# Second layer: four ScalarE Identity activations in place of four VectorE tensor_scalar operations for the normalised rows

## The chip, the cores and the metric

The kernel runs on one core of a Trainium2 chip. A core has five engines with queues of their own that meet only at semaphores: TensorE (PE in the rows, PEld its weight loads), VectorE (DVE), ScalarE (ACT), GpSimd (POOL) and SyncE (SP), which here only starts DMAs. The metric is the device time of one execution in microseconds (us).

## What is computed

Two layers act on 4 x 1024 tokens of width 128. Each layer normalises the rows, computes an attention branch `s` and a feed-forward branch, and adds their gated product to the tokens:

```
x = L0_attn_x
xn = _layernorm(x);  s = attention(xn);            g = silu(mixture_of_experts(xn));  x = x + s * g
xn = _layernorm(x);  s = deformable_attention(xn); g = silu(lora_feed_forward(xn));   x = x + s * g

def _layernorm(x, axis=-1, eps=1e-05):
    m = jnp.mean(x, axis=axis, keepdims=True)
    v = jnp.var(x, axis=axis, keepdims=True)
    return (x - m) / jnp.sqrt(v + eps)
```

The change concerns the second `_layernorm`. Its input is the sum `x + s * g` of the first layer, called the mixed rows here.

## The kernel before

The 4096 tokens are 32 tiles of 128 rows, and the second layer takes them in eight chunks `c` of `GROUP = 4` tiles (`c = 2*b + k`; chunks 0, 1, 6 and 7 are written out, 2 to 5 run in a loop over `b`). Every engine has its own hand-written program with a function `chunk`; within an engine the order is that of the code, and semaphores tie the engines together. The stages overlap by one chunk: while chunk `c` is in its feed-forward part, the rows of chunk `c + 1` are mixed, normalised and turned.

The mixed rows of chunk `c + 1` go this way. POOL adds `gs` to the tokens (`mix_x`, L469). VectorE takes moments of the four tiles (`mixed_stats`: `bn_stats` L1131, `bn_aggr` L1139, into `mv[0]`). POOL makes `rstd[0]` with an add and a power (`deviation`, L420 and L421). VectorE normalises the four tiles, one `tensor_scalar` each, into `xn2` (the buffer `xn_stage[0]`) at L1145. TensorE transposes them (`xn_turn`, L975), ScalarE copies the result out as `xT` (`xT_out`, L665), and TensorE multiplies it with the weights of the points and of the LoRA branch (`project`, L996 and L1001).

Around it, in one loop turn:

- **VectorE**: `outputs(c-1)` (L1448, L1450), `mixed_stats(c+1)`, `lora_parts(c)` (L1412, L1414), `ratio(c-2)` (L1455), `mixed_norm(c+1)` (L1145), `sample_weights` for the last rows (a product L1422, a pair sum L1426), `hidden_sum` (four of L1441), `gate(c+2)` (L1321), `sum_points` (L1434), then `token_parts` and `point_weights` of the next chunk (L1354 to L1404).
- **POOL**: `mix_x(c+1)` L469, `gated(c+2)` L463, `deviation(c+1)`, its own share of `sample_weights(c)` in two parts (product L478 and pair sum L482, twice), `finish` (L495), `product(c-1)` (L489). In chunks 0 and 1 eight indirect DMAs that gather rows (L448) follow.
- **ScalarE**: the last part of `hats(c)` (six distances L679, then L688), in even chunks `row_values_out` L704, then `relu1(c)` (four of L727), `xT_out(c+1)` L665, `ff_tanhs` (four of L734 with a scale per partition, then L739), `gate_tanhs` L661, `loraT_out` L710 and the exponentials, distances and hats of the next chunk.
- **TensorE**: `feed_in` (L1043), `feed_first` (L1048), `xn_turn(c+1)` (L975), `feed_second` (L1054, which waits for `relu1`), `project(c+1)`, `feed_out` (L1070, which waits for `hidden_sum`), `sums_turn` (L1063), `sample` (L1079).

The first chunk's rows are normalised earlier, in the last steps of the first layer's attention (`attention(ATT1, ...)`), where a table `beside` names what an engine does after step `p`. VectorE had `mixed_stats(0)` after step 5 and `mixed_norm(0)` after step 6; ScalarE had `xT_out(0)` after step 6.

## Time and profile before

| what | us |
|---|---|
| time of a run, median of 3 (lowest to highest) | 461.19 (460.44 to 461.26) |
| profiled execution, first to last instruction (its span) | 460.3 |
| VectorE busy | 357.6 (78%) |
| TensorE matmuls busy | 379.4 (82%) |
| ScalarE busy | 261.0 (57%) |
| POOL busy | 192.0 (42%) |
| second layer's chunks 2 to 5, one each (start of L1145 to the next) | 26.5, 28.1, 26.5, 27.7 |

The profile gives the profiled execution's span and no longer time for it; the median of the runs is 0.9 us above this span. Busy shares are averages over two layers with different limits, so a step of the second layer is read in its own stretch: first the chain of work that ended last, then the timeline of each engine in one chunk. In a timeline row the first number is the start, the second the time from the start of the first to the end of the last of the merged instructions; an instruction that is held counts as running while it is held.

### The profile page before, as it was taken

The page shows a single profiled execution, that of the slowest core. Times are in us where ns is not written, and L with a number is a line of the kernel's source. Part 1 is how long each engine was busy: PE and PEld are TensorE (multiplying, and loading weights), DVE is VectorE, ACT ScalarE, POOL GpSimd, SP SyncE. Part 2 cuts the span into 40 slices and gives each one's busy share as a digit, 9 for nine tenths or more (in the row PEclk, how much of TensorE's full clock was granted, in tenths as well). Part 3 has the DMA queues.
Part 4 walks back from the last instruction along what each step waited for, and adds up shares of the span by engine and source line. Part 5 has one row for each costly group of instructions (what it writes and reads, how often), then busy time and mean ns, then how long its engine had stood idle before and what let it go on. Part 6 is the DMA issues. An engine that isn't in the chain of part 4 may idle for free.

```text
span 460.3 us, 8439 instructions
## 1 busy us (share of the span) xinstructions
PE 379.4 (82%) x2201; PEld 282.7 (61%) x2202; DVE 357.6 (78%) x937; ACT 261.0 (57%) x578; POOL 192.0 (42%) x166
## 2 busy tenths in 40 slices
PE   0558989999889999999577886969978697897974
PEld 0456667777689999987443552826537373563734
DVE  2475788778666666676668699999999999999973
ACT  1556656766634434447236477674937658394862
POOL 1332001777600000005774847795442846427271
PEclk9979999999999999999977898998989899898998
DMA  8981000111122222211010100100000000000001
GB/s 235 418 239 36 1 1 1 51 46 46 46 64 68 68 68 64 68 35 31 24 46 0 30 18 1 40 6 26 0 23 2 20 3 0 23 0 23 2 23 46
DMA packets 28857, 22.34 MB, mean 49 GB/s; under 512 B 2849, under 2 KB 27042, under 8 KB 28578
## 3 DMA queue, kind: packets, MB, share of 16 engines
q1 hardware_dynamic: 24768, 12.33, 9.3%
q10 hardware_dynamic: 2018, 5.55, 3.3%
q0 software_dynamic: 2048, 4.20, 3.1%
q8 instruction: 9, 0.15, 0.1%
q14 instruction: 14, 0.11, 0.1%
HBM read 12.76 MB, written 9.31 MB: 48 GB/s over the span
## 4 chain that ended last, share of the span: by engine, by line
PE 34%; DVE 29%; POOL 13%; issue 11%; DMA 6%; ACT 5%; DVEq 1%; SPq 1%; POOLq 0%; ACTq 0%
DVE xn_stage L1145 10%; PE psum L934 8%; PE psum L926 8%; POOL xs_sorted L442 7%; PE psum L1054 5%; DMA x_tok<-in_x 5%; POOL fc_sb L448 3%; ACT xn_tok L679 2%; DVE xn_tok L1422 2%; PE psum L1070 2%; DVE stats L1131 1%; PE psum L843 1%; PE psum L975 1%; DVE xnT L1426 1%; DVE projT_sb L1441 1%
## 5 line engine op out<-in xcount | busy, mean ns | idle before, releaser
L448 POOL DMA_INDIRECT fc_sb<-ys_sorted,slot x32 | 33.8, 1055 | 94.6 <-DMA ys_sorted<-ys 85.7
L1145 DVE TENSOR_SCALAR xn_stage<-x_tok,mv,rstd 128x128 f32 (+1 forms) x64 | 59.7, 984 | 7.0 <-POOL rstd L421 6.4
L442 POOL DMA_INDIRECT xs_sorted<-xn_tok,slot x32 | 35.4, 1107 | 50.4 <-DVE slot L1221 40.9
L934 PE MATMUL psum<-projT_sb,hT 128*128 x312 | 42.2, 278 | 0.8 <-ACT ys L643 0.8
L926 PE MATMUL psum<-xsT,hidden 128*128 128x128 f32 x312 | 41.9, 278 | 0.5 <-DVE xsT L1277 0.5
L601 ACT ACTIVATE score<-score,nmax 128x1024 f32<-128x1024 f32 (+7 forms) x32 | 24.8, 774 | 26.9 <-DVE nmax L1235 25.8
L867 PE MATMUL psum<-v_tok,probT 128*128 (+1 forms) x288 | 38.6, 279 | 1.7 <-DVE s_tok L1247 1.5
L926 PEld LDWEIGHTS psum<-xsT,hidden 128*128 128x128 f32 x312 | 37.8, 192 | 1.9 <-issue 0.9
L934 PEld LDWEIGHTS psum<-projT_sb,hT 128*128 128x128 f32 x312 | 37.9, 192 | 1.5 <-issue 1.4
L1054 PE MATMUL psum<-xnT,loraB_sb 128*128 128x512 f32 x64 | 38.7, 761 | 0.0
L867 PEld LDWEIGHTS psum<-v_tok,probT 128*128 128x128 f32 x288 | 34.6, 191 | 4.5 <-DVE s_tok L1247 2.5
L843 PE MATMUL psum<-xnT,qT 128*128 (+4 forms) x96 | 36.5, 489 | 0.4 <-ACT qT L568 0.4
L643 ACT ACTIVATE ys<-psum 128x128 f32<-128x128 f32 x39 | 10.8, 277 | 43.9 <-PE psum L934 43.9
L1070 PE MATMUL psum<-woT_sb,projT_sb 128*128 128x128 f32 x256 | 31.4, 276 | 2.7 <-DVE projT_sb L1441 2.7
L1070 PEld LDWEIGHTS psum<-woT_sb,projT_sb 128*128 128x128 f32 x256 | 30.1, 192 | 5.5 <-DVE projT_sb L1441 3.6
L420 POOL TENSOR_SCALAR rstd<-mv 128x4 f32<-128x4 f32 x16 | 4.4, 274 | 68.6 <-DVE mv L1139 68.6
L1290 DVE COPY hidden<-fc_sb 128x512 f32 x39 | 16.6, 426 | 21.0 <-issue 21.0
L1048 PE MATMUL psum<-score,loraB_sb 128*128 128x512 f32 x64 | 30.7, 624 | 0.7 <-DVE score L1412 0.7
L975 PE MATMUL psum<-cst,xn_stage 128*128 128x128 f32 x32 | 7.3, 369 | 28.1 <-DVE xn_stage L1145 28.1
L1043 PE MATMUL psum<-xnT,wiT_sb 128*128 128x512 f32 x64 | 29.4, 600 | 0.0
L1234 DVE CUSTOM_DVE_ANT_0 score<-score,hidden 128x1024 f32<-128x1024 f32 (+7 forms) x32 | 24.3, 759 | 6.2 <-DVE hidden L1232 6.2
L1283 DVE TENSOR_SCALAR h_relu<-psum 128x512 f32<-128x512 f32 x39 | 26.6, 683 | 1.6 <-PE psum L926 1.6
(182 smaller groups left out, 931.2 us busy)
## 6 DMA issues: line engine op xcount, KB each, us to landing
xs_sorted<-zeros SPq DMA_DIRECT2D x1, 2496.0 KB, 11.2
xs<-xs_sorted SPq DMA_DIRECT2D x39, 64.0 KB, 1.9
ys_sorted<-ys SPq DMA_DIRECT2D x39, 64.0 KB, 1.6
x_tok<-in_x SPq DMA_DIRECT2D x4, 512.0 KB, 14.8
fc_sb<-in_fc ACTq DMA_DIRECT2D x1, 2048.0 KB, 11.5
projT_sb<-in_projT ACTq DMA_DIRECT2D x1, 2048.0 KB, 16.3
out<-probT SPq DMA_DIRECT2D x4, 256.0 KB, 2.3
out<-score SPq DMA_DIRECT2D x4, 256.0 KB, 2.3
```

Source lines behind the costliest of these rows:

```text
L442: pool.indirect_dma_start(out=xs_dram, out_offset=bass.IndirectOffsetOnAxis(ap=slot[:, i:i + 1], axis=0), in_=xn_tok[:, i, :], in_offset=N ...
L448: pool.indirect_dma_start(out=g_tok[:, i, :], out_offset=None, in_=ys_dram, in_offset=bass.IndirectOffsetOnAxis(ap=slot[:, i:i + 1], axis= ...
L843: ins = pe.matmul(score_banks(p)[:, k:k + w], qT[p % 2][:, :], xnT[:, bass.ds(b * SEQ + k, w)], start=True, stop=True)
L867: ins = pe.matmul(tile_of(bank[7], 0), tile_of(probT[p % 2], k), token_tile(v_tok, BT * b + k), start=(k == 0), stop=(k == j))
L926: ins = pe.matmul(tile_of(bank[2 + u % 2], k), tile_of(fc_stage[u % 2], k), xsT[u % 2][:, :], start=True, stop=True)
L934: ins = pe.matmul(tile_of(bank[6 + u % 2], 0), tile_of(hT[u % 2], k), projT_sb[:, bass.ds(at + k * D, D)], start=(k == 0), stop=(k == HB - 1))
L1043: pe.matmul(bank[f], tile_of(wiT_sb, f), xT, start=True, stop=False, skip_group_check=True)
L1048: pe.matmul(bank[f], tile_of(loraB_sb, f), lora1T, start=False, stop=True, skip_group_check=True).then_inc(inter1_done, 1)
L1054: pe.matmul(bank[f], tile_of(loraB_sb, f), lora21T, start=False, stop=True, skip_group_check=True).then_inc(inter2_done, 1)
L1070: ins = pe.matmul(tile_of(bank[0], t), tile_of(hsum[f], t), woT_sb[:, f, :], start=(f == 0), stop=(f == FB - 1))
L1145: ins = dve.tensor_scalar(normed[:, t, :], row_tile(t), mv[u][:, t, 0:1], rstd[u][:, t:t + 1], ALU.subtract, ALU.mult)
L1283: dve.tensor_scalar(h_relu[u % 2][:, :], bank[2 + u % 2], 0.0, None, ALU.max).then_inc(h_ready, 1)
```

## The change

The four `tensor_scalar` operations of `mixed_norm` on VectorE, which compute `(x - mean) * rstd`, are gone. In their place VectorE computes one column per tile, `shift = -mean * rstd` (one `scalar_tensor_tensor` of 128 x 4 with two inputs in SBUF), and ScalarE runs four Identity activations `rstd * x + shift` of 128 x 128 each, scale and bias both a column per partition. A semaphore `shift_ready` leads from one to the other, and `xn2_ready` now comes from ScalarE. On ScalarE the four stand ahead of `relu1(c)` in a chunk, and in the attention's last steps after step 5.

```diff
+        shift = sb("shift", [P, GROUP])
...
+            def mixed_norm(c):
+
+                if not isinstance(c, int) or c:
+                    act.wait_ge(xn2_turned, c)
+                act.wait_ge(shift_ready, c + 1)
+                for t in range(GROUP):
+                    ins = act.activation(xn2[:, t, :], token_tile(x_tok, GROUP * c + t), ACT.Identity,
+                                         bias=shift[:, t:t + 1], scale=rstd[0][:, t:t + 1])
+                ins.then_inc(xn2_ready, 1)
...
-            attention(ATT1, False, {2: lambda: gate_tanhs(0), 6: lambda: xT_out(0)})
+            attention(ATT1, False, {2: lambda: gate_tanhs(0), 5: lambda: mixed_norm(0), 6: lambda: xT_out(0)})
...
+                if last < 2:
+                    mixed_norm(c + 1)
                 relu1(c)
                 if last < 2:
                     xT_out(c + 1)
...
-            def mixed_norm(c):
-                if not isinstance(c, int) or c:
-                    dve.wait_ge(xn2_turned, c)
+            def mixed_shift(c):
+
+                if not isinstance(c, int) or c:
+                    dve.wait_ge(xn2_ready, c)
                 dve.wait_ge(rstd_ready, GROUPS + c + 1)
-                normalise(x_tile(c), xn2, 0, GROUP).then_inc(xn2_ready, 1)
...
+                dve.scalar_tensor_tensor(shift[:, :], mv[0][:, :, 0], -1.0, rstd[0][:, :], ALU.mult, ALU.mult).then_inc(shift_ready, 1)
...
-            attention(ATT1, False, {3: lambda: gate(0), 5: lambda: mixed_stats(0), 6: lambda: mixed_norm(0)})
+            attention(ATT1, False, {3: lambda: gate(0), 5: lambda: mixed_stats(0), 6: lambda: mixed_shift(0)})
...
                 if last < 2:
-                    mixed_norm(c + 1)
+                    mixed_shift(c + 1)
                 if not first:
                     sample_weights(c, k)
```

VectorE's program in the loop, second chunk of a turn, before:

```order
L1455 SCALAR_TENSOR_TENSOR xnT<-probT,xnT 128x512
L1332 REGISTER_ALU
L1145 TENSOR_SCALAR xn_stage<-x_tok,mv,rstd 128x128 x4
L1421 REGISTER_ALU
L1422 TENSOR_TENSOR xn_tok<-xn_tok,score 128x1536
```

And with the change (lines behind the edits have other numbers: 1469 is `ratio`, 1436 the product of `sample_weights`):

```order
L1469 SCALAR_TENSOR_TENSOR xnT<-probT,xnT 128x512
L1346 REGISTER_ALU
L1347 SCALAR_TENSOR_TENSOR shift<-mv,rstd 128x4
L1435 REGISTER_ALU
L1436 TENSOR_TENSOR xn_tok<-xn_tok,score 128x1536
```

One small instruction stands where four stood; nothing else of VectorE moves.

ScalarE's program at the attention's last two steps, before (L606 copies the turned probabilities out, L665 is `xT_out(0)`):

```order
L606 ACTIVATE probT<-psum 128x384
L601 ACTIVATE score,ssum<-score,nmax 128x512
L606 ACTIVATE probT<-psum 128x512 x2
L665 ACTIVATE xnT<-psum 128x512
L661 ACTIVATE xnT_stage<-fc_sb 128x512
```

And with the change:

```order
L607 ACTIVATE probT<-psum 128x384
L602 ACTIVATE score,ssum<-score,nmax 128x512
L607 ACTIVATE probT<-psum 128x512
L670 ACTIVATE xn_stage<-x_tok,shift,rstd 128x128 x4
L607 ACTIVATE probT<-psum 128x512
L676 ACTIVATE xnT<-psum 128x512
L662 ACTIVATE xnT_stage<-fc_sb 128x512
```

The last copy of probabilities, which the last attention step of TensorE needs, now stands behind the four activations. In a chunk of the loop the four stand in the same way between the last L699 (L688 before, `hats`) and the first L738 (L727 before, `relu1`).

## Rows read from the trace of the kernel before

**Rows 1.** The chain that ended last, by line, from 300 to 425 us.

```profile
by line: DVE xn_stage L1145 25.2%; issue 15.7%; PE psum L1054 11.3%; DVE xn_tok L1422 4.4%; DVE stats L1131 3.2%; DVE xnT L1426 3.1%; DVE score L1362 3.1%; DVE projT_sb L1441 2.8%; DVE xnT L1414 2.7%; ACT xn_tok L679 2.5%; PE psum L975 2.5%
```

**Rows 2.** Groups by line, VectorE, first layer (0 to 60 us): busy us, mean ns.

```profile
L1145 DVE TENSOR_SCALAR xn_stage<-x_tok,mv,rstd 128x128 f32 x24 | 7.0, 335 | 3.4 <-POOL rstd L421 2.9 <-PE psum L799 0.5
```

**Rows 3.** Timeline of VectorE in chunk 5: start us, us, instruction.

```profile
384.82 6.92 DVE L1145 TENSOR_SCALAR xn_stage<-x_tok,mv,rstd 128x128 f32 x4
391.67 2.84 DVE L1422 TENSOR_TENSOR xn_tok<-xn_tok,score 128x1536 f32<-128x1536 f32 x1
394.54 1.93 DVE L1426 TENSOR_TENSOR xnT<-xn_tok 128x768 f32<-128x768 f32 x1
396.40 2.71 DVE L1441 SCALAR_TENSOR_TENSOR projT_sb<-psum,neg_bi,projT_sb 128x512 f32<-128x512 f32 x4
399.04 0.67 DVE L1321 SCALAR_TENSOR_TENSOR xnT_stage<-xnT_stage 128x512 f32<-128x512 f32 x1
```

**Rows 4.** Timeline of POOL in the same chunk 5.

```profile
384.65 2.48 POOL L478 TENSOR_TENSOR xn_tok<-xn_tok,score 128x1024 f32<-128x1024 f32 x1
387.21 1.04 POOL L482 TENSOR_TENSOR xnT<-xn_tok 128x512 f32<-128x512 f32 x1
388.21 2.34 POOL L478 TENSOR_TENSOR xn_tok<-xn_tok,score 128x1024 f32<-128x1024 f32 x1
390.63 1.04 POOL L482 TENSOR_TENSOR xnT<-xn_tok 128x512 f32<-128x512 f32 x1
391.62 1.27 POOL L495 TENSOR_TENSOR score<-xnT,x_tok 128x512 f32<-128x512 f32 x1
394.39 1.27 POOL L489 TENSOR_TENSOR xnT<-probT 128x512 f32<-128x512 f32 x1 [1.50 <-issue]
```

**Rows 5.** Timeline of POOL in chunk 7, where no rows are normalised.

```profile
441.61 2.79 POOL L495 TENSOR_TENSOR score<-xnT,x_tok 128x512 f32<-128x512 f32 x1
```

**Rows 6.** Timeline of VectorE after chunk 5's L469 on POOL: a small two-input operation.

```profile
401.07 0.82 DVE L1357 TENSOR_TENSOR gl<-gl,gmax 128x32 f32<-128x32 f32 x1
```

**Rows 7.** Timeline of ScalarE in chunk 5.

```profile
385.86 1.48 ACT L688 ACTIVATE xn_tok<-xn_tok 128x1536 f32<-128x1536 f32 x1
387.25 2.40 ACT L727 ACTIVATE projT_sb<-psum,cols 128x512 f32<-128x512 f32 x4
392.99 1.27 ACT L734 ACTIVATE probT<-probT,val_sum 128x128 f32<-128x128 f32 x4
```

**Rows 8.** Timeline of TensorE in chunk 5; in brackets its idle time before.

```profile
391.81 0.66 PE L975 MATMUL psum<-cst,xn_stage 128*128 128x128 f32 x4 [3.30 <-DVE xn_stage L1145]
392.30 5.30 PE L1054 MATMUL psum<-xnT,loraB_sb 128*128 128x512 f32 x8
```

**Rows 9.** Timeline of VectorE in the even chunk 4.

```profile
358.32 6.92 DVE L1145 TENSOR_SCALAR xn_stage<-x_tok,mv,rstd 128x128 f32 x4
368.03 0.96 DVE L1426 TENSOR_TENSOR xnT<-v_tok 128x768 f32<-128x768 f32 x1
371.70 0.68 DVE L1321 SCALAR_TENSOR_TENSOR xnT_stage<-xnT_stage 128x512 f32<-128x512 f32 x1
```

**Rows 10.** Timelines of VectorE and TensorE at the end of the first layer's attention.

```profile
227.99 2.09 DVE L1145 TENSOR_SCALAR xn_stage<-x_tok,mv,rstd 128x128 f32<-128x128 f32 x4 [1.17 <-POOL rstd L421]
226.88 1.16 PE L867 MATMUL psum<-v_tok,probT 128*128 128x128 f32 x8 [1.50 <-DVE s_tok L1247]
```

**Rows 11.** Timelines of VectorE and POOL in chunks 0 and 1 and at chunk 2's start.

```profile
238.98 1.87 DVE L1385 TENSOR_TENSOR chosen<-cst,top_f 128x32 f32<-128x32 f32 x1
249.21 6.04 DVE L1145 TENSOR_SCALAR xn_stage<-x_tok,mv,rstd 128x128 f32<-128x128 f32 x4
261.80 1.75 DVE L1422 TENSOR_TENSOR v_tok<-v_tok,score 128x1536 f32<-128x1536 f32 x1
286.92 1.28 POOL L489 TENSOR_TENSOR xnT<-probT 128x512 f32<-128x512 f32 x1 [3.12 <-ACT probT L734]
300.58 0.87 DVE L1131 BATCH_NORM_STATS2 stats<-x_tok 128x6 f32 x4 [0.77 <-POOL x_tok L469]
```

More of the change, by code:

```diff
@@ L284, in build @@
         waits_passed = sem("waits_passed")
-        var_ready, rstd_ready = sem("var_ready"), sem("rstd_ready")
+        var_ready, rstd_ready, shift_ready = sem("var_ready"), sem("rstd_ready"), sem("shift_ready")
         gs_gated, x_mixed, chosen_ready, val_ready = sem("gs_gated"), sem("x_mixed"), sem("chosen_ready"), sem("val_ready")
```

## The prediction, made before the changed kernel ran

> **What bounds the kernel now.** I read the chain that ended last first, then the timelines of one chunk engine by engine. In chunks 2 to 5 a quarter of the chain is the very group that the change removes [rows 1]. The reader should then ask why: the same operation on the same shape takes 335 ns on average in the first layer [rows 2], yet four take 6.92 us in chunk 5 [rows 3], where 4 x 0.335 = 1.34 would do. Beside it POOL runs L478, L482, L478, L482 from 384.65 to 391.67 [rows 4]. Each of the four ends at the end of one POOL instruction, and the next POOL instruction starts in that moment. So the two engines take turns, one instruction each, and VectorE pays the length of POOL's. About 6.92 - 1.34 = 5.6 us a chunk is waiting, not work.
>
> The second thing to see is that this isn't peculiar to `tensor_scalar`. L1422, with two inputs in SBUF, is issued at 391.67 while L495 runs until 392.89, and takes 2.84: 1.22 of waiting and 1.62 of work [rows 3, 4]. L1426 takes 1.93 beside POOL's L489 [rows 3, 4] and 0.96 where nothing is beside it [rows 9]. It holds the other way too: L495 takes 1.27 [rows 4] but 2.79 in chunk 7 [rows 5]. A tiny operation waits as well: L1357 on 32 columns takes 0.82 [rows 6]. L1441, one input of which is in PSUM, keeps its pace of 2.71 for four [rows 3].
>
> The Trainium skill says this as a rule (SBUF — State Buffer, SBUF: two separate sides): VectorE and GpSimd share one pair of ports as an exclusive lock, for VectorE operations in a two-port mode or with two inputs in SBUF, and whoever starts first keeps it for its whole instruction. By that rule the removed stall is not POOL's fault alone but a toll on any such operation, and the trace agrees (2.84 against 1.62 for L1422).
>
> **The change part by part, in chunk 5.** *Removed:* 6.92 us of VectorE. *Added on VectorE:* the shift, 128 x 4 with two inputs in SBUF. It is issued where the first L1145 was, at 384.82, 0.17 after POOL's L478 began [rows 3, 4]. Its own length is under the 0.82 of L1357; the wait is the question. Bounds: 0.2 if it slips past, 2.4 if it is held to the end of L478 at 387.13. I take 2.4, because L1357 on 32 columns was held [rows 6]. The shift is ready at 387.2.
>
> *Added on ScalarE:* four Identity activations. The nearest row is L734, same shape with a scale per partition, 1.27 for four [rows 7]; the upper bound is L727, four times as many columns with a bias per partition, 2.40. I take 1.6, near L734 and a little more for the second column. They start when `hats` ends, at 385.86 + 1.48 = 387.34 [rows 7], so here the shift's wait costs them nothing, and end at 388.95. `relu1`, which ran at 387.25, follows until 391.35. TensorE turns the rows at 389.0 instead of 391.81 [rows 8], 2.8 earlier, and ends that at 389.65; `feed_second` needs the first relu (389.6), then 5.30 as now [rows 8], ending at 395.0 instead of 397.6.
>
> *What VectorE then meets:* `sample_weights` moves forward into the stretch in which POOL does its own. With strict turns: L482 runs 387.2 to 388.25; L1422 works 388.25 to 389.85; POOL's second L478 (2.34) has been waiting and runs to 392.2; L1426 works to 393.05 (0.82 of its 0.96 once the wait is over); L482 runs to 394.1, L495 to 395.35, L489 to 396.65. The four L1441 run from 393.05 to 395.75 (2.71); `feed_second` is just in time, so its lateness behind `relu1` is covered by L1426's wait, and without that cover it would cost up to 1 us. L1321 (two inputs in SBUF) comes at 395.7 into L489 and is held to 396.65, ending at 397.25 instead of 399.71. **Gain in chunk 5: 2.46 us.** Of 5.6 us of waiting, L1422, L1426 and L1321 take back most: the waits pass to the next operations of the same kind. Behind L1321 the order and the waits are those of before, and everything downstream (`sum_points`, token parts, TensorE's turns of the sums) hangs on VectorE, so it follows.
>
> *Even chunks.* In chunk 4 L1426 wasn't held (0.96), so L1321 ended 371.70 + 0.68 - 358.32 = 14.06 after the start of L1145, against 14.89 in chunk 5 [rows 3, 9]. The walk above gives 397.25 - 384.82 = 12.4 in both, so an even chunk gains 14.06 - 12.4 = 1.66. POOL's rows in even chunks are the same within 0.02, except that L489 comes later.
>
> *The first layer's end.* Here the four L1145 took only 2.09, held once [rows 10]. Now the shift is held as the first of them was (to about 229.3), the activations end at 230.9, the last copy of probabilities, which stands behind them on ScalarE, ends 0.6 later, and only then does TensorE's last mixing step (1.16, at 226.88 before [rows 10]) run, and the turn behind it. It ends at about 233.9 instead of 231.25: 2.6 lost. But the token parts of chunk 0 then run into POOL's tokens anyway: L1385 takes 1.87 [rows 11] for work that needs 0.2, since POOL holds the ports there at a time set by its gathers. About 2 of the 2.6 fall into such waits; 0.6 stays, between 0 and 2.6.
>
> *Chunks 0 and 1.* In chunk 0 the rows were done at 249.21 + 6.04 = 255.25 [rows 11]; now the shift finds POOL not yet started, the activations end near 251.5 (with the 0.6 in it), and relu, `xT_out` and the `hats` behind them on ScalarE (about 2.4 + 0.6 + 4.0) let L1422 start near 258.5 instead of 261.80 [rows 11]: 3.3 earlier. About 1.2 goes back where VectorE now runs into POOL's mixing and gating behind the gathers, an estimate from one POOL instruction of 1.27. In chunk 1 VectorE ends up waiting for POOL's `mix_x` (0.77 at L1131 [rows 11]), which stands behind L489 and eight gathers; L489 comes only 0.7 earlier there, since POOL's share is now held by L1422. Together 3.3 - 1.2 + 0.7 = 2.8, say 2.7, between 0 and 5.
>
> **Sum:** 2.7 (up to chunk 1) + 2 x 2.46 (chunks 3, 5) + 3 x 1.66 (chunks 2, 4, 6) = 12.6 us. Chunk 7 has no step to gain. The profiled span is 460.3, so 447.7; with the 0.9 by which the median of the runs lies above it, **448.6 us**.
>
> **A rule against the change.** By engine time alone the move isn't a saving: 1.34 on VectorE unheld [rows 2] against 1.27 to 2.40 on ScalarE. The Trainium skill says so too (ScalarE: Activation LUTs, Rules for kernel authors): adds and multiplies belong on VectorE, not on ScalarE. By that price the eight sets on the chain would cost 8 x 0.3 = 2.4 more, 462.7 to 463.6; that is a rival, with 0.03, since in rows 3 the operation costs 6.92, not 1.34.
>
> **The rivals.**
> 1. *The shift slips past POOL* (4 columns against the 32 of L1357). Then L1422 waits for L478 once, works until 388.75, L1426 ends at 390.6 after one L482, and `hidden_sum` waits for TensorE, ending near 394.1. Some 4.2 a chunk: 5 x 4.2 + 2.7 = 23.7, **437.5**. Against it: L1357. Chance 0.10.
> 2. *ScalarE in series.* `relu1` now stands behind a wait for VectorE, and `feed_second` behind `relu1`; if the activations take 2.4 and more, or the turns leave L1321 behind both L495 and L489 in full, a chunk gains about 1: **454**. Chance 0.15.
> 3. *All of the toll passes on, and the loss at the first layer's end stays.* Every POOL instruction of `sample_weights`, L495 and L489 passes ahead of one VectorE operation; the place is L1422 to L1321. It decides from the point where L1321 ends 14.9 us after the shift is issued, as before; then only the 2.6 of the first layer's end is left: **463.8**, slower. For it: POOL has 2.48 + 1.04 + 2.34 + 1.04 + 1.27 + 1.27 = 9.4 us of holding to hand out. Against it: L1441 takes none of it. Chance 0.06.
> 4. *No change* within 0.2%, by a mixture of 2 and 3: 0.03.
>
> **How the numbers follow.** The forecast has 0.63, rivals 0.10, 0.15, 0.06, 0.03, and the rule 0.03. 0.2%, about 0.9 us, is what a measurement of this kernel can tell from no change. Faster: 0.63 + 0.10 + 0.15 = 0.88; same 0.03; slower 0.09. The range runs from rival 1 (437) to a little above rival 2 (456); it leaves out 0.12 and the edges. It takes in the bounds of the early chunks (0 to 5 in place of 2.7) and of the shift.
>
> **What would show it.** The period of chunks 2 to 5 should fall by 1.7 and 2.5 in turn (26.5, 28.1, 26.5, 27.7 before). The shift should last about 2.4 beside L478; L1422 about 2.6 and L1426 about 3.1, both behind POOL; four activations 1.6; TensorE's idle time before the turn under 1 us instead of 3.30; the last step of the first layer's attention some 4 us later. I'd be wrong if the shift takes 0.2, if `relu1` or `feed_second` becomes what `hidden_sum` waits for, or if Identity costs far more than L734.

## The result and the profile after

| | before | after |
|---|---|---|
| time, median (lowest to highest), us | 461.23 (460.44 to 462.91), 4 runs | 449.50 (446.45 to 451.33), 4 runs |
| ratio, 95% interval | | 0.9735 (0.9681 to 0.9788) |
| span of the profiled execution, us | 460.3 | 448.6 |

A second set of six runs of the changed kernel, beside new runs of the kernel before, gave 447.81 us and the ratio 0.9728 (0.9668 to 0.9788) to these. The prediction was 448.6.

The first line of the page, with the busy time of each engine, shows where the work went, but not yet why the time fell.

```profile
PE 376.3 (84%) x2201; PEld 283.7 (63%) x2202; DVE 335.3 (75%) x913; ACT 272.8 (61%) x610; POOL 204.2 (46%) x166
```

VectorE is busy 22.3 us less than before (357.6), ScalarE 11.8 more (261.0) and POOL 12.2 more (192.0), although POOL has no work more: what is held counts as busy, so a part of the waiting has gone over to POOL. The chain that ended last, from 300 to 425 us, says the same from the other side:

```profile
by line: issue 15.5%; ACT xn_tok L690 8.2%; DVE score L1448 6.7%; ACT xn_tok L699 5.7%; DVE shift L1347 5.6%; PE psum L1083 5.1%; DVE xnT L1440 4.3%; DVE xn_tok L1436 3.8%; DVE projT_sb L1455 3.8%; DVE score L1376 3.8%; ACT projT_sb L738 3.
```

Where one group had 25.2% [rows 1], the shift has 5.6%; the other groups at the head are `hats` on ScalarE (L690, L699), `sum_points` (L1448) and `feed_out` (L1083). TensorE's second feed-forward product, 11.3% before, is no longer among the first.

**Chunk 5**, which answers to [rows 3, 4, 7, 8]; columns as there (L1347 is the shift, L1436 and L1440 `sample_weights`, L1455 `hidden_sum`, L1334 `gate`). VectorE:

```profile
378.62 2.33 DVE L1347 SCALAR_TENSOR_TENSOR shift<-mv,rstd 128x4 f32<-128x4 f32 x1
381.30 2.36 DVE L1436 TENSOR_TENSOR xn_tok<-xn_tok,score 128x1536 f32<-128x1536 f32 x1 [0.35 <-ACT xn_tok L699]
383.69 3.00 DVE L1440 TENSOR_TENSOR xnT<-xn_tok 128x768 f32<-128x768 f32 x1
386.62 2.71 DVE L1455 SCALAR_TENSOR_TENSOR projT_sb<-psum,neg_bi,projT_sb 128x512 f32<-128x512 f32 x4
389.25 1.48 DVE L1334 SCALAR_TENSOR_TENSOR xnT_stage<-xnT_stage 128x512 f32<-128x512 f32 x1
```

POOL in the same stretch:

```profile
378.45 2.48 POOL L479 TENSOR_TENSOR xn_tok<-xn_tok,score 128x1024 f32<-128x1024 f32 x1
381.00 1.04 POOL L483 TENSOR_TENSOR xnT<-xn_tok 128x512 f32<-128x512 f32 x1
382.00 3.88 POOL L479 TENSOR_TENSOR xn_tok<-xn_tok,score 128x1024 f32<-128x1024 f32 x1
385.96 1.63 POOL L483 TENSOR_TENSOR xnT<-xn_tok 128x512 f32<-128x512 f32 x1
```

ScalarE and TensorE there:

```profile
381.17 1.63 ACT L670 ACTIVATE xn_stage<-x_tok,shift,rstd 128x128 f32 x4
...
382.86 0.66 PE L988 MATMUL psum<-cst,xn_stage 128*128 128x128 f32 x4 [0.37 <-ACT xn_stage L670]
383.43 3.70 PE L1067 MATMUL psum<-xnT,loraB_sb 128*128 128x512 f32 x8
```

Read the ends against the starts of the other engine. The shift, four columns, ends when POOL's L479 ends (380.93). L1436 waits for L483 (to 382.04) and works to 383.66. POOL's next L479 is issued at 382.00, but takes 3.88 in place of 2.34: 1.6 of that is L1436 working. L1440 then waits for L479 (385.88). The toll of [rows 3], the waits behind POOL's instructions, has been spread over the shift, L1436, L1440 and L1334, and POOL pays its part. `gate` ends at 390.73, 12.11 us after the shift began, against 14.89 before.

**By stretches**, from the start of one chunk's `mixed_stats` (the first L1144, before L1131) to the next, called a step below; the last column is the profile of the second set of runs:

| stretch | before | after | after, second set |
|---|---|---|---|
| start of chunk 0's statistics | 224.99 | 226.26 | 226.8 |
| from there to 300.58 (chunks 0 and 1) | 75.59 | 72.75 | 72.9 |
| chunk 2 | 26.54 | 25.49 | 24.38 |
| chunk 3 | 28.10 | 25.52 | 25.66 |
| chunk 4 | 26.52 | 25.52 | 24.60 |
| chunk 5 | 27.69 | 25.00 | 25.00 |
| chunks 6 and 7, to the end | 50.87 | 48.06 | 46.9 |

The 1.3 us of the first line lie ahead of the first changed instruction; between the two profiles of the changed kernel it differs by 0.5. **Chunk 4** shows what both even chunks do in this profile. VectorE first, then POOL, then TensorE behind the first half of `feed_out`, and the wait that it causes:

```profile
353.12 2.33 DVE L1347 SCALAR_TENSOR_TENSOR shift<-mv,rstd 128x4 f32<-128x4 f32 x1
355.37 1.75 DVE L1436 TENSOR_TENSOR v_tok<-v_tok,score 128x1536 f32<-128x1536 f32 x1
...
359.03 3.33 DVE L1455 SCALAR_TENSOR_TENSOR projT_sb<-psum,neg_bi,projT_sb 128x512 f32<-128x512 f32 x4 [0.20 <-PE psum L1067]
...
362.48 1.51 DVE L1334 SCALAR_TENSOR_TENSOR xnT_stage<-xnT_stage 128x512 f32<-128x512 f32 x1
363.91 2.15 DVE L1448 TENSOR_TENSOR score<-xnT 128x896 f32<-128x896 f32 x1
...
355.51 2.51 POOL L483 TENSOR_TENSOR xnT<-v_tok 128x512 f32<-128x512 f32 x1
...
368.16 1.09 PE L1076 MATMUL psum<-cst,score 128*112 128x128 f32 x8 [2.60 <-DVE score L1376]
369.08 3.30 PE L1083 MATMUL psum<-woT_sb,projT_sb 128*128 128x128 f32 x16
...
374.93 0.69 DVE L1464 SCALAR_TENSOR_TENSOR probT<-psum,row_bias 128x512 f32<-128x512 f32 x1 [1.03 <-PE psum L1092]
```

Here L1436 follows the shift without a gap and keeps POOL out: L483 takes 2.51 in place of 1.04. `gate` ends 10.87 after the shift's start, 3.2 earlier than the 14.06 before. Then it is given back: L1448 is held by POOL's L490 (2.15 where 1.08 is its length), and TensorE, idle for 2.60, does the second half of `feed_out` in 3.30 at a granted clock of 0.55 (the share of TensorE's full clock that the profile records), where the same line takes 1.95 elsewhere; VectorE waits 1.03 for what stands behind it. `hidden_sum` (L1455) waits 0.20 for `feed_second` (L1067) and then goes at TensorE's pace, 3.33 where four of them alone take 2.71.

In the second set's profile chunk 2 runs like this but for the last wait, while chunk 4 runs like chunk 5. VectorE and POOL there:

```profile
355.45 2.38 DVE L1436 TENSOR_TENSOR v_tok<-v_tok,score 128x1536 f32<-128x1536 f32 x1 [0.34 <-ACT v_tok L699]
...
363.44 1.49 DVE L1334 SCALAR_TENSOR_TENSOR xnT_stage<-xnT_stage 128x512 f32<-128x512 f32 x1
...
355.18 1.04 POOL L483 TENSOR_TENSOR xnT<-v_tok 128x512 f32<-128x512 f32 x1
```

Here `hats` (L699) ends a little after the shift, L1436 waits 0.34 for it, and POOL's L483 goes first. `gate` ends 12.13 after the shift's start (352.80), and nothing is given back behind it. In chunks 1 to 6 of the two profiles it is the same each time: where `hats` is done before the shift ends, L1436 goes first and L483 takes 2.51 (seven times); where L1436 waits 0.23 to 0.35 for `hats`, POOL goes first and L483 takes 1.04 (five times).

### The profile page after: what moved, and what is told of

It is laid out like the page before. It is cut to its first block, busy times and chain, and to the rows that moved or that the text cites. A ratio compares the mean times of both kernels' runs of the same rounds, so it can differ in the third digit from the quotient of the medians.

```text
span 448.6 us, 8464 instructions
## 1 busy us (share of the span) xinstructions
PE 376.3 (84%) x2201; PEld 283.7 (63%) x2202; DVE 335.3 (75%) x913; ACT 272.8 (61%) x610; POOL 204.2 (46%) x166
## 4 chain that ended last, share of the span: by engine, by line
PE 33%; DVE 26%; POOL 13%; issue 11%; ACT 11%; DMA 6%; DVEq 1%; SPq 1%; ACTq 0%; POOLq 0%
PE psum L939 8%; PE psum L947 8%; POOL xs_sorted L443 8%; DMA x_tok<-in_x 5%; ACT xn_tok L690 3%; PE psum L880 2%; PE psum L1083 2%; DVE score L1448 2%; DVE score L1247 2%; ACT xn_tok L699 2%; PE psum L856 2%; DVE shift L1347 2%; DVE xn_tok L1436 2%; POOL fc_sb L449 2%; DVE xnT L1440 2%
## 5 line engine op out<-in xcount | busy, mean ns | idle before, releaser
L880 PE MATMUL psum<-v_tok,probT 128*128 (+1 forms) x288 | 40.2, 287 | 3.3 <-ACT probT L607 3.1
L880 PEld LDWEIGHTS psum<-v_tok,probT 128*128 128x128 f32 x288 | 36.4, 200 | 5.9 <-issue 4.2
L939 PEld LDWEIGHTS psum<-xsT,hidden 128*128 128x128 f32 x312 | 39.1, 197 | 1.5 <-issue 1.3
L1083 PE MATMUL psum<-woT_sb,projT_sb 128*128 128x128 f32 x256 | 34.3, 292 | 2.7 <-DVE projT_sb L1455 2.7
L1083 PEld LDWEIGHTS psum<-woT_sb,projT_sb 128*128 128x128 f32 x256 | 32.7, 206 | 5.5 <-DVE projT_sb L1455 3.6
L1247 DVE CUSTOM_DVE_ANT_0 score<-score,hidden 128x1024 f32<-128x1024 f32 (+7 forms) x32 | 27.1, 847 | 6.2 <-DVE hidden L1245 6.2
L1056 PE MATMUL psum<-xnT,wiT_sb 128*128 128x512 f32 x64 | 31.1, 628 | 0.0
L867 PE MATMUL psum<-cst,score 128*128 128x128 f32 x144 | 22.3, 283 | 8.7 <-ACT score L602 8.5
L1067 PE MATMUL psum<-xnT,loraB_sb 128*128 128x512 f32 x64 | 29.4, 602 | 0.0
L867 PEld LDWEIGHTS psum<-cst,score 128*128 128x128 f32 x144 | 16.5, 143 | 19.2 <-ACT score L602 13.0
```

The source lines that it names most:

```text
L867: ins = pe.transpose(tile_of(turn_bank(p, k // 4), k % 4), tile_of(score[p % 4], k), ident)
L880: ins = pe.matmul(tile_of(bank[7], 0), tile_of(probT[p % 2], k), token_tile(v_tok, BT * b + k), start=(k == 0), stop=(k == j))
L939: ins = pe.matmul(tile_of(bank[2 + u % 2], k), tile_of(fc_stage[u % 2], k), xsT[u % 2][:, :], start=True, stop=True)
L1056: pe.matmul(bank[f], tile_of(wiT_sb, f), xT, start=True, stop=False, skip_group_check=True)
L1067: pe.matmul(bank[f], tile_of(loraB_sb, f), lora21T, start=False, stop=True, skip_group_check=True).then_inc(inter2_done, 1)
L1083: ins = pe.matmul(tile_of(bank[0], t), tile_of(hsum[f], t), woT_sb[:, f, :], start=(f == 0), stop=(f == FB - 1))
```

## The experiments

### Is it the toll, or VectorE's work?

Both kernels with POOL's share of `sample_weights` cut to 16 columns of each product and four of each pair sum, so that most of the weighting of these rows is left out:

```diff
-                steps.link(pool.tensor_tensor(rows_of.rearrange("p (r m) -> p r m", m=M), rows_of.rearrange("p (r m) -> p r m", m=M),
-                                              over(weight, last - first), ALU.mult))
+                steps.link(pool.tensor_tensor(rows_of[:, 0:16], rows_of[:, 0:16], weight[:, 0:16], ALU.mult))
...
-                pool.tensor_tensor(pair_rows(first, last), pairs(rows_of, 0), pairs(rows_of, 1), ALU.add).then_inc(pool_pairs_ready, 1)
+                pool.tensor_tensor(pair_rows(first, last)[:, 0:4, :], pairs(rows_of, 0)[:, 0:4, :], pairs(rows_of, 1)[:, 0:4], ALU.add).then_inc(pool_pairs_ready, 1)
```

> The kernel before with POOL's share of sample_weights cut to 16 columns of each product and 4 of each pair sum, so most of the sampling weights of rows 0 to 7 are left out; every semaphore stays. POOL then hardly holds the shared port beside the normalisation. Theory (port): the four tensor_scalar operations take about 1.4 instead of 6.92 us, L1422 is held less, so some 5 to 7 us a chunk go in chunks 0 to 6: 415 to 432 us. Rival (VectorE's work counts, not the port): the four take what they took, 455 us or more.

> The changed kernel with the same cut of POOL's share of sample_weights (same part left out). Theory (port): the shift takes about 0.2 us, L1436 and L1440 are not held, and the change is worth little or nothing once POOL is out of the way: within 4 us of the cut kernel before, to either side (1.4 us a chunk of VectorE's work saved, 1.6 us of ScalarE's added in front of relu1). Rival (less work on VectorE): still 10 us or more faster than the cut kernel before.

Measured: the kernel before so cut 422.09 us, ratio 0.9139 (0.9035 to 0.9244); the changed one 428.85, 0.9286 (0.9199 to 0.9372). Without POOL's work the change loses 6.8 us by the medians of two runs each (419.27 and 424.90 against 427.38 and 430.31); the intervals overlap a little. One chunk of VectorE in each, the cut kernel before (L1144) first, then the cut changed kernel:

```profile
333.81 1.11 DVE L1144 TENSOR_SCALAR xn_stage<-x_tok,mv,rstd 128x128 f32 x4
335.62 2.13 DVE L1421 TENSOR_TENSOR v_tok<-v_tok,score 128x1536 f32<-128x1536 f32 x1 [0.70 <-ACT v_tok L687]
```

```profile
342.41 0.18 DVE L1346 SCALAR_TENSOR_TENSOR shift<-mv,rstd 128x4 f32<-128x4 f32 x1
343.97 2.35 DVE L1435 TENSOR_TENSOR v_tok<-v_tok,score 128x1536 f32<-128x1536 f32 x1 [1.39 <-ACT v_tok L698]
```

With little POOL work the four normalisations take 1.11 us instead of 6.92, and the shift 0.18 instead of 2.33. The time that the shift frees becomes a longer wait for ScalarE, which is the later engine there and now has 1.6 more. So where POOL leaves the ports free, less work on VectorE gains nothing: the rival, 10 us or more faster even so, falls, and the change pays only beside POOL's instructions. How the gain divides there the pair can't say, since in the cut kernels ScalarE is the later engine. By the rows of chunk 5, `gate` comes 2.78 earlier (14.89 - 12.11); VectorE's own work fell by about 1.2 of that, an estimate (1.34 for four normalisations [rows 2], 0.18 for the shift alone), and the rest is less waiting. The size missed: 6.8 is more than the 4 that the theory allowed, and the spans differ by 11.0. Of these 4.9 lie in the first step: TensorE's last mixing step comes 2.5 later there (232.05 against 229.55), behind the activations on ScalarE, and `project` takes 3.03 at a granted clock of 0.50 against 1.62 at 1.00. The rest is 0.6 to 1.3 us in five of the six other steps and 0.7 behind them.

### The toll goes by instructions

The kernel before with each normalisation in two parts, 126 columns written as 3 x 42 and 2 columns. It was meant to bring the operation into a form that keeps off the port.

```diff
-                normalise(x_tile(c), xn2, 0, GROUP).then_inc(xn2_ready, 1)
+                for t in range(GROUP):
+                    row = x_tile(c)(t)
+                    dve.tensor_scalar(xn2[:, t, 0:126], row[:, 0:126].rearrange("p (a b) -> p a b", a=3), mv[0][:, t, 0:1],
+                                      rstd[0][:, t:t + 1], ALU.subtract, ALU.mult)
+                    ins = dve.tensor_scalar(xn2[:, t, 126:128], row[:, 126:128], mv[0][:, t, 0:1], rstd[0][:, t:t + 1],
+                                            ALU.subtract, ALU.mult)
+                ins.then_inc(xn2_ready, 1)
```

> The kernel before, with the four normalising tensor_scalar operations of the second layer kept on VectorE, but each cut into 126 + 2 columns, the 126 read as 3 x 42 and written as 126, so that input and output differ in shape and VectorE should read and write through one port each. No work leaves VectorE; it gets four more instructions a chunk. Theory (the removed 6.92 us were turns at a port shared with POOL): the eight instructions of a chunk are no longer held, take 2.0 to 2.8 us in all, and most of the change's gain appears: 446 to 454 us. Rival (the gain comes from giving VectorE less work): nothing gained, 460 to 465 us, as there is more work on VectorE, not less. If the operations are still held beside POOL, the form still uses both ports, and the run tells nothing.

Measured: 478.43 us, ratio 1.0342 (1.0269 to 1.0416). VectorE in chunk 5:

```profile
398.96 2.39 DVE L1335 TENSOR_SCALAR xn_stage<-x_tok,mv,rstd 128x126 f32 x1
401.27 1.13 DVE L1337 TENSOR_SCALAR xn_stage<-x_tok,mv,rstd 128x2 f32 x1
402.32 2.44 DVE L1335 TENSOR_SCALAR xn_stage<-x_tok,mv,rstd 128x126 f32 x1
404.68 1.14 DVE L1337 TENSOR_SCALAR xn_stage<-x_tok,mv,rstd 128x2 f32 x1
405.74 1.36 DVE L1335 TENSOR_SCALAR xn_stage<-x_tok,mv,rstd 128x126 f32 x1
407.02 0.28 DVE L1337 TENSOR_SCALAR xn_stage<-x_tok,mv,rstd 128x2 f32 x1
```

Both parts are held, so the run says nothing on a form that would slip past. It shows something else: five instructions wait for POOL's five in turn, and the two-column one pays 1.13 where it takes 0.28 once POOL has stopped. The toll here is one POOL instruction for each instruction of VectorE, for 2 columns as for 126: eight instructions took 8.8 us where four took 6.92.

### Who inherits the shift's wait?

The changed kernel with the shift made on POOL, in two small operations behind `rstd`, and gone from VectorE:

```diff
+                    steps.link(pool.tensor_tensor(shift[:, :], mv[u][:, :, 0], rstd[u][:, :], ALU.mult))
+                    alone(pool, waits_passed)
+                    pool.tensor_scalar(shift[:, :], shift[:, :], -1.0, None, ALU.mult).then_inc(shift_ready, 1)
...
-                dve.scalar_tensor_tensor(shift[:, :], mv[0][:, :, 0], -1.0, rstd[0][:, :], ALU.mult, ALU.mult).then_inc(shift_ready, 1)
```

> The changed kernel with the shift computed on POOL by two operations on four columns behind rstd, and none of it left on VectorE. Theory (the wait belongs to whichever VectorE operation with two SBUF inputs comes next): the 2.33 us of the shift don't come off. In odd chunks the product of the sample weights waits for ScalarE's hats until 381.3 as now, gain 0; in even chunks the activations start 0.7 earlier, gain up to 0.8. POOL has 0.4 to 1.2 us more in a chunk. Together 447 to 450 us. Rival (the shift's wait is a cost of its own that nobody inherits): 2 us a chunk come off, 437 to 441 us.

Measured: 448.07 us, ratio 0.9688 (0.9553 to 0.9822). The rival (437 to 441) falls; the time is in the theory's range, but its parts aren't. VectorE's chunk 4:

```profile
356.18 2.63 DVE L1440 TENSOR_TENSOR v_tok<-v_tok,score 128x1536 f32<-128x1536 f32 x1 [1.81 <-ACT v_tok L706]
358.85 1.68 DVE L1444 TENSOR_TENSOR xnT<-v_tok 128x768 f32<-128x768 f32 x1
```

Where the shift was held for 2.33, VectorE now waits 1.81 for `hats` on ScalarE and 0.9 in the product behind it (2.63 against 1.75), held by POOL. Most of the wait is inherited, but not all: chunks 2 to 5 take 24.90, 24.29, 23.71 and 24.04, 0.5 more in the first and 0.9 to 1.4 less in the others than the second set of the changed kernel. In the steps before, POOL's extra operations stand ahead of its tokens and gathers, while VectorE's shift had hardly been held for the first two sets of rows (0.37 and 0.16): they are 1.1, 0.8 and 1.3 longer (22.15, 27.21, 26.66 against 21.09, 26.39, 25.40). The two balance.

### The order on ScalarE

`relu1` ahead of the Identity activations in the chunks:

```diff
+                relu1(c)
                 if last < 2:
                     mixed_norm(c + 1)
-                relu1(c)
                 if last < 2:
                     xT_out(c + 1)
```

> The changed kernel with ScalarE's relu of the feed-forward part ahead of the four Identity activations in the chunks. Theory (in odd chunks the turn of the rows and the second feed-forward product lie on TensorE's path, and the turn stands ahead of that product): the activations end up to 2.4 us later, the turn with them, and the second product behind it; it costs 1 to 2 us in a chunk, 455 to 463 us. Rival (hidden_sum stands behind the held sample weights anyway, which cover it): within 1 us of 449.5.

Measured: 456.20 us, ratio 0.9873 (0.9745 to 1.0002). The total fits the theory, the place doesn't. The steps of chunks 2 to 4 are 24.66, 25.53 and 24.68, within 0.3 of the second set's: the rival is right there. The loss is 1.0 and 2.6 in the two steps before them (246.68 to 302.01), 1.5 in chunk 5, and 4.9 behind it. TensorE in chunks 4 and 6 of this run:

```profile
360.98 0.66 PE L988 MATMUL psum<-cst,xn_stage 128*128 128x128 f32 x4 [2.61 <-ACT xn_stage L670]
361.47 3.60 PE L1067 MATMUL psum<-xnT,loraB_sb 128*128 128x512 f32 x8
...
412.66 0.66 PE L988 MATMUL psum<-cst,xn_stage 128*128 128x128 f32 x4 [2.61 <-ACT xn_stage L670]
413.16 5.29 PE L1067 MATMUL psum<-xnT,loraB_sb 128*128 128x512 f32 x8
```

TensorE is idle for 2.61 ahead of the turn in both. In one the product behind it takes 3.60 at a granted clock of 1.00, in the other 5.29 at 0.68. In the loop's chunk 4 the later turn alone costs nothing, then, while a lower clock can follow the longer idle time. How much of the whole loss is that clock isn't shown: in chunk 6 the turn itself also comes 2.1 later after the statistics than in the second set (9.29 against 7.21).

### Is the lower clock what the even chunks give back?

Products of 128 x 128 whose results nobody reads, put into TensorE's idle time behind the first half of `feed_out`: sixteen in every chunk but the first, then ten in the loop's even chunks alone (the edit shown).

```diff
                 feed_out(c, 0, GROUP if first else GROUP // 2)
+                for t in range(fill):
+                    pe.matmul(tile_of(bank[1], t % 4), tile_of(hsum[0], t % 4), woT_sb[:, 0, :], start=True, stop=True)
                 sums_turn(b, k, last)
```

> The changed kernel with 16 idle 128 x 128 products on TensorE behind the first half of feed_out (into a PSUM bank that is free there, result unused), in every chunk but the first. They fill TensorE's wait of some 2.5 us for VectorE's L1376. In chunks 2 and 4 the second half of feed_out takes 3.30 us instead of 1.95 behind that wait, and VectorE's L1464 then waits 1.03 us for the sampling products. Theory (TensorE's lower clock after the idle time takes back about 1 us in those chunks): the second half takes 1.9 to 2.0 everywhere, the wait at L1464 goes, 2 to 4 us gained against the changed kernel: ratio to before 0.965 to 0.970. Rival (the clock doesn't matter, VectorE sets the pace): no gain or 1 to 2 us lost, ratio 0.973 to 0.980.

> The changed kernel with ten extra products of 128x128 on TensorE (results unused) in the 2.6 us in which it has nothing to do behind the first half of feed_out, in chunks 2 and 4 alone. Theory (that idle time is followed by a lower granted clock, and the slower second half of feed_out makes VectorE wait 1.0 us): the steps of chunks 2 and 4 go from 25.5 to 24.6 us and nothing else moves, 447.8 us (447 to 448.5). Rival (the clock was not what made VectorE wait, or the products delay the turn of the sums): 449.5 to 451.

Measured: sixteen 453.57 us, ratio 0.9821 (0.9756 to 0.9885), slower than the changed kernel by their times, though the intervals just overlap; ten 449.26, 0.9736 (0.9628 to 0.9844), the same. With sixteen, chunk 4's TensorE reads:

```profile
365.44 3.74 PE L1109 MATMUL psum<-woT_sb,projT_sb 128*128 128x128 f32 x32
...
369.89 1.95 PE L1083 MATMUL psum<-woT_sb,projT_sb 128*128 128x128 f32 x16
```

Each product shows as two matmuls (x32), so sixteen last 3.74 and overfill the gap. The second half of `feed_out` keeps 1.95, and chunks 2 and 4 take 24.65; but in chunks 6 and 7 the filling stands on TensorE's path (from 399.75 to the end 53.0 against 48.06). With ten the steps of chunks 2 and 4 are 24.41 and 24.60, as the theory has it, and still the run decides nothing, for the unchanged kernel's second set had 24.38 and 24.60 with no filling at all. The two profiles of that one kernel answer the question by themselves. Chunk 2's TensorE in the first:

```profile
317.13 1.08 PE L1076 MATMUL psum<-cst,score 128*112 128x128 f32 x8 [2.57 <-DVE score L1376]
318.05 3.45 PE L1083 MATMUL psum<-woT_sb,projT_sb 128*128 128x128 f32 x16
```

and in the second set:

```profile
317.77 1.08 PE L1076 MATMUL psum<-cst,score 128*112 128x128 f32 x8 [2.57 <-DVE score L1376]
318.69 1.95 PE L1083 MATMUL psum<-woT_sb,projT_sb 128*128 128x128 f32 x16
```

The same program and the same 2.57 of idle time; the granted clock behind it is 0.53 in one and 1.00 in the other, and the chunk is 1.1 longer where it fell. In the second set's chunk 4 it didn't fall either, but that chunk also ran in another order (above).

### The end of the first layer, and a kernel with both edits

ScalarE's first `mixed_norm` behind the last copy of probabilities, which it had been holding up:

```diff
-            attention(ATT1, False, {2: lambda: gate_tanhs(0), 5: lambda: mixed_norm(0), 6: lambda: xT_out(0)})
+            attention(ATT1, False, {2: lambda: gate_tanhs(0), 6: lambda: (mixed_norm(0), xT_out(0))})
```

> The changed kernel with ScalarE's four Identity activations of the first chunk moved behind the last copy of the attention's probabilities. Theory (that copy stood behind the activations, which wait for the shift until 230.5 us, so TensorE's last mixing step came at 232.8): the last mixing step runs some 4 us earlier, the turn of the rows starts near 232.3 instead of 234.5, and the token parts of the first chunk get ahead of POOL's sum of tokens at 240.8, so the second chunk's statistics come 2.5 to 3.5 us earlier than 247.1; of that 1 to 3.5 us reach the end: 446 to 448.5 us. Rival: POOL's gathers set the early chunks whatever comes ahead of them, the second chunk's rows are no earlier at its end, and the time stays at 449.5 (449 to 450).

Measured: 449.63 us, ratio 0.9738 (0.9620 to 0.9857): no change. The steps as far as they concern the edit came as expected (the turn of the rows at 232.02 instead of 234.53), but the second statistics only 0.4 earlier (246.64). What stands between is `project`, a line that takes 1.62 in the changed kernel's first profile (granted clock 0.99) and 3.04 here (0.50), and VectorE's `chosen` met POOL's L470 again (1.13 for 0.19 of work). Up to 436 us the run was still 1.4 ahead; then the last stage took it back. TensorE there, the two halves of `feed_out` and the turn of the sums between them, after the edit:

```profile
434.71 2.46 PE L1083 MATMUL psum<-woT_sb,projT_sb 128*128 128x128 f32 x16 [2.71 <-DVE projT_sb L1455]
436.97 1.92 PE L1076 MATMUL psum<-cst,score 128*112 128x128 f32 x8
438.68 2.40 PE L1083 MATMUL psum<-woT_sb,projT_sb 128*128 128x128 f32 x16
```

The granted clock of the middle one is 0.50. In the changed kernel the three take 2.05, 1.04 and 1.95, at 1.00, behind 2.72 of idle time. So the rival's time came, though not by its reason: the rows were earlier, and the last stage lost it. The last runs joined what the others had shown: the early edit; the shift on POOL only from the fourth chunk's rows on, where it is held; and, in one of two kernels, ten products in the last chunk's idle time. The unchanged kernel ran beside them (its second set, above).

```diff
-                    deviation(GROUPS + c + 1)
+                    deviation(GROUPS + c + 1, shifted=not first and not (isinstance(b, int) and b == 0))
...
+                for t in range(10 if last else 0):
+                    pe.matmul(tile_of(bank[5], t % 4), woT_sb[:, t % 4, :], woT_sb[:, 0, :], start=True, stop=True)
                 feed_out(c, 0, GROUP if first else GROUP // 2)
...
+                if not isinstance(c, int) or c > 2:
+                    return
                 if not isinstance(c, int) or c:
                     dve.wait_ge(xn2_ready, c)
```

> The changed kernel once more, unchanged, as the measure for the two others on the same chip. Expected 449.5 us (446.5 to 451.5), ratio 0.970 to 0.978 to the kernel before.

> The changed kernel with two edits: the first chunk's Identity activations behind the last copy of probabilities, and from the fourth chunk's rows on the shift made on POOL; the first three shifts stay on VectorE, where the first two ran unheld. By the steps of the two runs that had one edit each: the third chunk starts at 272.2, the fourth at 297.6, then steps of 24.9, 24.3, 23.7 and 24.0 us to 394.5, and 48.1 to 49.9 us from there: 442.6 to 444.4 for the span and some 0.9 more for the median, 443.5 to 445.3, ratio to the unchanged kernel of this call 0.986 to 0.991. Rival: what is gained early goes into TensorE's lower clock in the last chunk, as it did with the first edit alone: 447 to 449.5.

> The same, with ten extra products on TensorE (results unused) in the last chunk, in the 2.4 to 2.7 us in which it waits for hidden_sum. Theory (the granted clock of the last stage fell behind that idle time: 0.57 between 436 and 440 us in the two runs with one edit, 1.00 with the changed kernel): the two halves of feed_out and the turn of the sums come back to 2.0, 1.04 and 1.95 us, the last chunk from its statistics to the end is 48.1 us, 1.5 less than in the run with the first edit alone. Rival: the clock of that stage falls or doesn't fall without regard to this idle time, and the two kernels are equal within 0.5 us.

| kernel | median (lowest to highest) of 6 runs, us | ratio to before, 95% |
|---|---|---|
| the changed kernel | 447.81 (443.70 to 449.81) | 0.9728 (0.9668 to 0.9788) |
| with both edits | 445.28 (443.60 to 447.47) | 0.9676 (0.9623 to 0.9729) |
| with both and ten products | 443.91 (440.69 to 447.22) | 0.9659 (0.9598 to 0.9719) |

Both come out faster than the changed kernel by their medians, 2.5 and 3.9 us; the intervals overlap, so the order of the three is likely rather than settled. The steps are 23.70, 24.26, 23.71 and 24.32 in chunks 2 to 5 (expected 24.9, 24.3, 23.7, 24.0), so the first is 1.2 shorter than expected and the others fit, and from the last statistics to the end 49.9 without the ten products and 48.2 with them. The last stage with them:

```profile
425.58 2.40 PE L1114 MATMUL psum<-woT_sb 128*128 128x128 f32 x20
428.16 2.05 PE L1090 MATMUL psum<-woT_sb,projT_sb 128*128 128x128 f32 x16 [0.18 <-DVE projT_sb L1466]
430.05 1.04 PE L1083 MATMUL psum<-cst,score 128*112 128x128 f32 x8
430.93 1.95 PE L1090 MATMUL psum<-woT_sb,projT_sb 128*128 128x128 f32 x16
```

Without them the first half of `feed_out` (L1090) takes 3.66 at a granted clock of 0.54, behind 2.41 of idle time; with them it takes 2.05 at 1.00. That is one profile of each; since an idle time of this length isn't always followed by the lower clock, one profile can't prove the filling. And of the 3.4 us between the two spans 2.35 lie in the first step, far ahead of the filling.

## Why the prediction was right, and where it wasn't

**Right: what bounds.** The 6.92 us were mostly waiting, not work: with little POOL work the same four take 1.11, and the change then loses.

**Right: the shift is held, and where the wait goes.** 2.33 measured, 2.4 taken; four activations 1.63 in the row above, 1.6 taken; TensorE's idle time before the turn 0.37, under 1 said. L1440 took 3.00 where about 3.1 was said, L1436 2.36 where 2.6 was. The order of turns in chunk 5 was that of the walk, and `gate` ended 12.11 after the shift began, against 12.43.

**Right in sum, wrong in its parts: odd and even chunks.** Chunks 3 and 5 gained 2.58 and 2.69, predicted 2.46. Chunks 2 and 4 gained 1.05 and 1.00 in the first profile, 2.16 and 1.92 in the second, predicted 1.66. The step that failed is "strict turns" for the even chunks: L1436 got the port straight behind the shift in chunks 2 and 4 of the first profile and chunk 2 of the second, so `gate` came 3.2 earlier, not 1.66. Two terms that the walk left out took it back: L1448 (`sum_points`), which was said to have the waits of before, was held 1.07 longer, and the second half of `feed_out` fell to the lower clock in the first profile, 1.03. One of the prediction's own signs of being wrong stands there too: `hidden_sum` waits for `feed_second` (above). Chunk 4 of the second profile followed the walk after all: L1436 wasn't ready, POOL went first, `gate` ended at 12.13 (12.43 said), and the step gained 1.92. So the walk's even chunk exists, but it comes only where ScalarE is a few tenths of a microsecond late.

**Mis-sized: chunk 6.** It was counted as one of three even chunks, 1.66. From the shift's start (before: L1145) to `ratio` of the next chunk it took 20.6 against 23.5 (424.21 - 403.62 and 435.99 - 412.51), 2.9 less: no `gate` stands there to be held, and `feed_second` took 3.67 instead of 5.12.

**Mis-sized: `feed_second`.** 5.30 was taken over from before, where its granted clock was 0.68; it took 3.70 at 1.00. The idle time of 3.30 ahead of it was gone, and the lower clock with it. In the odd chunks it was covered by L1440's wait, so the sum didn't feel it. In the even chunks of the first profile `hidden_sum` hung on it (3.33 for 2.71, behind 0.20), so there the faster product (3.70 at 1.00 against 4.79 at 0.75 before, in chunk 4) is part of what `gate` gained. How much, no run separates.

**The early chunks.** 2.7 was predicted up to 300.58, with 0.6 lost at the first layer's end. By the steps it was 2.84 (75.59 - 72.75), and 2.7 in the second set, but not in those parts: the three steps gained 0.29, 1.30 and 1.25. The delay on ScalarE was there and a little larger, 3.1 instead of 2.6 (`gate` comes 4.3 later than before, 1.3 of it from the later start). Its reason is another: the shift wasn't held to the end of a POOL instruction, as was said for 229.3, but came only at 230.11, since `s_tok` (L1260), which stands ahead of it on VectorE, waited for TensorE until 229.84; it then took 0.37:

```profile
230.51 1.65 ACT L670 ACTIVATE xn_stage<-x_tok,shift,rstd 128x128 f32<-128x128 f32 x4 [3.50 <-DVE shift L1347]
232.07 0.57 ACT L607 ACTIVATE probT<-psum 128x512 f32<-128x512 f32 x1
...
232.79 1.95 PE L880 MATMUL psum<-v_tok,probT 128*128 128x128 f32 x8 [3.06 <-ACT probT L607]
...
236.77 0.69 DVE L1334 SCALAR_TENSOR_TENSOR xnT_stage<-xnT_stage 128x512 f32<-128x512 f32 x1 [1.57 <-ACT xnT_stage L662]
```

(232.43 before for the last.) It cost nothing in the end: the first step is 20.81 against 21.10. In part that is the wait for POOL's tokens, as said; in part it is TensorE's clock, since `project` took 1.62 here and 3.04 before (granted 0.99 and 0.50). The second set, with 3.03 there, has 21.09, so with `project` as slow as before nothing was lost either.

**Luck in the sum.** The forecast had 12.6 off the span, and 11.7 came off. The changed stretches gained 13.0: chunks 2 and 4 together 1.3 less than said, the stage from chunk 6 on 1.2 more, the others 0.5 more. Another 1.3 was lost ahead of the first changed instruction. That these come to within a microsecond of 448.6 is luck, and so is the early sum with its wrong parts; chunks 3 and 5 are not.

**The rivals.** The shift slipping past POOL (437.5) and the whole toll passing on (463.8) are excluded by its 2.33 and by `gate`'s 12.11. ScalarE in series (454) didn't come as a time, though the wait of `hidden_sum` for `feed_second` that it names showed in the even chunks. Work added to ScalarE as a loss (the rival with 2.4 us) shows in the cut pair, once POOL leaves the ports alone, as 0.6 to 1.3 us a step; with POOL's work it is outweighed. The Trainium skill's rule that stood behind that rival (ScalarE: Activation LUTs, Rules for kernel authors) keeps adds and multiplies on VectorE; the cut pair, 6.8 us slower, agrees with it; the uncut pair, 11.7 us faster, doesn't.

## What to carry to other kernels

When the same small operation takes 0.3 us in one stage and 1.7 in another, look at what POOL does in that moment before counting engine time: the price here was up to one POOL instruction for each VectorE instruction, so fewer instructions pay less, and moving one pays only if what comes next doesn't inherit the wait. Walk the next three or four two-input operations through POOL's instructions, as far as the last of them in the chunk, and leave the gain at what remains at the end. Look, too, whether the engine that feeds the next operation is done in time: where it was late here, POOL went first. And keep an eye on where a gain leaves TensorE idle: the clock can fall there and take part of the gain back.

## What the runs showed of the hardware that was not expected

- A wait doesn't change hands strictly. VectorE's next two-input operation, issued as the last one ends, can go ahead of a waiting POOL instruction: POOL's L483 took 2.51 instead of 1.04 in chunk 4 (above). The Trainium skill (SBUF — State Buffer, SBUF: two separate sides) says that whoever starts first keeps the port pair for the whole instruction. The trace agrees in that chunk, where L1436 starts at 355.37 and L483 at 355.51. It doesn't in the run with two parts, where the two-column part starts at 401.27 and is held all the same behind POOL's L482, from 401.34 to 402.38. There L482 went first although VectorE's next instruction was ready, so what decides at the release stays open.
- Two columns are held as long as 126: 1.13 against 1.36 beside POOL instructions of 1.04 and 1.26.
- TensorE's granted clock behind an idle time of 2.6 us is not the same from run to run of one program: the second half of `feed_out` took 3.45 (granted 0.53, nearly all at the lower level, half of full speed) and 1.95 (granted 1.00) behind 2.57. `project` in the first chunk took 1.62 in four of the profiles (the changed kernel, the one with sixteen products, the one with both edits and ten, the cut kernel before) and 3.03 or 3.04 in the nine others, behind the same 0.69 of idle time in all thirteen. With 1.62 the token parts can get ahead of POOL: the first step is then 18.25 with the edit of the tail, 20.60 without that clock.
- The spread of the runs would fit that, but it isn't shown: 443.7 to 451.3 us over ten runs of the changed kernel, and only 453.50 to 454.65 in the four of the kernel with sixteen products; yet the four with ten products in chunks 2 and 4 alone lie within 2.0 us as well.
